# Repeated left operands in TensorE's products: the second matmul without its weight load

**Profiler page.** The page is one execution under the profiler, slowest core; times in us unless marked ns, Lnnn a source line. Parts: engine busy times, 40 slices in busy tenths (PEclk is TensorE's granted clock), DMA queues, the critical chain, the costliest instruction groups (busy, mean ns, idle before and its releaser), DMA issues.

```text
span 639.7 us, 24565 instructions; the slowest of 8 cores (614.2 to 639.7 us)
## 1 busy us (share of the span) xinstructions
PE 429.0 (67%) x10151; PEld 359.1 (56%) x10151; DVE 491.0 (77%) x867; ACT 285.9 (45%) x578; POOL 327.6 (51%) x618
## 2 busy tenths in 40 slices
PE   0000000000589998997989899989899989989985
PEld 0000000000277787786868778877787877878764
DVE  2679988889447886886868789777878977978853
ACT  0000000000157674674746576656656757657641
POOL 6000000000567786676666668684857776867710
PEclk9999999999869997998989899888989999989975
DMA  8999999999136989679595878895969987777563
GB/s 238 341 347 347 328 342 347 347 339 334 49 70 156 236 198 230 179 196 201 162 225 135 216 193 193 220 224 152 210 186 214 205 224 196 220 197 213 150 146 112
DMA packets 81875, 141.03 MB, mean 220 GB/s; under 512 B 9570, under 2 KB 58980, under 8 KB 75620
## 3 DMA queue, kind: packets, MB, share of 16 engines
q1 hardware_dynamic: 80640, 138.45, 78.1%
q10 hardware_dynamic: 1124, 1.01, 0.6%
HBM read 76.50 MB, written 25.17 MB: 159 GB/s over the span
## 4 chain that ended last, share of the span: by engine, by line
PE 57%; issue 7%; POOL 6%; DVE 1%; ACT 1%; POOLq 0%; ACTq 0%; DVEq 0%
PE ps L637 53%; PE ps L740 4%; POOL z_b L305 1%; POOL pooled_b L305 1%; POOL z_a L305 1%; POOL kl_a L336 1%; POOL scores L345 1%; POOL pooled_a L305 1%; DVE x_buf L537 0%; DVE folded_v L508 0%; DVE pl L531 0%; ACT folded_k L595 0%; ACT kv L588 0%; POOL k_b L340 0%; DVE kv L501 0%
## 5 line engine op out<-in xcount | busy, mean ns | idle before, releaser
L595 ACT ACTIVATE folded_k<-ps 128x1024 f32<-128x1024 f32 (+1 forms) x128 | 96.8, 808 | 121.0 <-PE ps L637 121.0
L477 DVE BATCH_NORM_STATS2 stats<-stat_x 128x6 f32<-128x512 f32 x192 | 116.5, 675 | 27.9 <-DMA stat_x<-stat_source 27.8
L581 ACT ACTIVATE kh_a<-pooled_a 128x128 f16<-128x128 f32 x64 | 19.9, 311 | 186.6 <-POOL pooled_b L305 186.4
L637 PE MATMUL ps<-ph,vw 96*128 96x64 f16 (+1 forms) x2048 | 92.9, 199 | 3.0 <-DVE pl L531 1.7
L637 PEld LDWEIGHTS ps<-ph,vw 96*128 96x128 f16 (+1 forms) x2048 | 78.2, 107 | 26.2 <-issue 24.0
L501 DVE SCALAR_TENSOR_TENSOR kv<-ps,kv 128x384 f16<-128x384 f32 x64 | 35.7, 558 | 72.4 <-ACT kv L588 72.4
L508 DVE TENSOR_TENSOR folded_v<-ps,folded_v 128x768 f16<-128x768 f32 (+1 forms) x128 | 87.4, 725 | 4.2 <-ACT folded_v L603 4.0
L637 PE MATMUL ps<-pl,vw 96*128 96x64 f16 (+1 forms) x1024 | 87.0, 198 | 0.0
L603 ACT ACTIVATE folded_v<-ps 128x768 f16<-128x768 f32 (+1 forms) x128 | 76.3, 648 | 14.4 <-PE ps L637 9.7
L349 POOL TENSOR_TENSOR rstd<-spread,power 128x2 f32<-128x2 f32 x1 | 0.7, 720 | 150.7 <-DVE spread L491 150.7
L637 PE MATMUL ps<-part,same_group 128*128 128x1 f32 x2 | 0.6, 363 | 115.1 <-DVE part L440 115.1
(11 more groups left out here) (106 smaller groups left out, 1091.3 us busy)
## 6 DMA issues: line engine op xcount, KB each, us to landing
stat_x<-stat_source SPq DMA_DIRECT2D x48, 1024.0 KB, 21.6
vw<-folded_v SPq DMA_DIRECT2D x384, 96.0 KB, 3.7
x_buf<-x SPq DMA_DIRECT2D x64, 384.0 KB, 5.9
y<-x_buf SPq DMA_DIRECT2D x64, 384.0 KB, 4.5
wkv<-Wkv ACTq DMA_DIRECT2D x1, 384.0 KB, 13.3
wq<-Wqt ACTq DMA_DIRECT2D x1, 256.0 KB, 17.0
wo<-Wo ACTq DMA_DIRECT2D x1, 192.0 KB, 8.7
out_bias<-out_bias_hl ACTq DMA_DIRECT2D x8, 0.4 KB, 6.2
```

The source lines that it names most:

```text
L477: last = nc.vector.bn_stats(stats[span][:, at:at + 6], stat_x[k][:, BN * b:BN * b + BN])
L581: nc.scalar.activation(kh_a[k][:], pooled_a[k][:], ACT.Copy)
L595: last = nc.scalar.activation(to, given, ACT.Copy)
L637: return nc.tensor.matmul(o, left, right, start=start, stop=stop, skip_group_check=True)
```

**Starting point.**

- time, median of 3 runs: 635.39 us (634.78 to 635.54)
- the profiled execution: its time, its span (slowest core): 641.4 us, 639.7 us
- spans of the eight cores in it: 614.2 to 639.7 us
- TensorE, products: busy, instructions: 429.0 us (67%), 10151
- TensorE, weight loads: busy, instructions: 359.1 us (56%), 10151
- VectorE / ScalarE / GpSimd busy: 491.0 (77%) / 285.9 (45%) / 327.6 us (51%)
- chain that ended last: TensorE 57%, "issue" 7%, GpSimd 6%
- TensorE, 195 to 625 us: idle put down to "issue": 29.3 us, 28 times, longest 2.9 us
- queue 8, instructions: 81 packets, 1.33 MB
- granted clock, mean, of the slowest core and of the one with the shortest span: 0.939 and 0.980

**Reference program.**

```python
WS, DR, HD, NHEAD, C = 8, 2, 32, 6, 192        # NQ = 64, NK = 16, SHIFT = 4
def _L0_conv_ref(x, Wq, bq, Wk, bk, Wv, bv, Wo, bo, rel_table):
    x = jnp.roll(x, (-SHIFT, -SHIFT), axis=(1, 2))
    xw = x.reshape(b, nh, WS, nw, WS, c).transpose(0, 1, 3, 2, 4, 5)
    xd = xw.reshape(b, nh, nw, DP, DR, DP, DR, c).max(axis=(4, 6))
    q = (xq @ Wq + bq); k = (xd @ Wk + bk); v = (xd @ Wv + bv)
    ...
    attn = jnp.einsum('hbwpc,hbwqc->hbwpq', q * scale, k) + bias[:, None, None]
    probs = jax.nn.softmax(jnp.where(mask, -jnp.inf, attn), axis=-1)
    out = jnp.einsum('hbwpq,hbwqc->hbwpc', probs, v)
    out = out @ Wo + bo
    ...
    return out
x = x + _L0_conv_ref(_gn(x), ...)
```

**Change tried.** Where two products in a row of terms have the same left operand, they are put next to each other (in the folds, with the other heads of the turn between them), and the second is issued by `mm_loaded` as a matmul instruction without its weight load: 3 in `keys_values`, 12 in `fold_keys`, 6 in `fold_values` and 16 in `attend`, 37 in a step. The order of the three terms changes in `keys_values`, `fold_values` and `attend`. The number of products stays the same.

```diff
--- before.py
+++ after.py
@@ -2,6 +2,7 @@
 import concourse.bass as bass
 from concourse import mybir
 from contextlib import ExitStack
+import math
 
 F32 = mybir.dt.float32
 F16 = mybir.dt.float16
@@ -636,6 +637,19 @@
 
                 return nc.tensor.matmul(o, left, right, start=start, stop=stop, skip_group_check=True)
 
+            def size_class(n):
+                return 32 if n <= 32 else 64 if n <= 64 else 128
+
+            def mm_loaded(o, left, right, start=False, stop=False):
+
+                tile = (size_class(left.shape[0]), size_class(math.prod(left.shape[1:])))
+                at = (left.start_partition(), o.start_partition())
+                return nc.tensor.add_instruction(mybir.InstMatmult(
+                    name=nc.get_next_instruction_name(), engine=mybir.EngineType.PE,
+                    ins=[nc.tensor.lower_ap(right), nc.tensor.lower_ap(left)], outs=[nc.tensor.lower_ap(o)],
+                    start_tensor_calc=start, stop_tensor_calc=stop, tile_size=tile, tile_position=at,
+                    bass_skip_group_check=True, ldweights=False))
+
             def of_scores():
                 return acc(P_S, WH * HK).rearrange("p (g k) -> p g k", g=WH)
 
@@ -652,7 +666,7 @@
                     pe.wait_ge(v_kv, n)
                 if n >= 5:
                     pe.wait_ge(v_y, n - 4)
-                operand = [(0, kh_a[k]), (1, kh_a[k]), (0, kl_a[k]), (2, k_b[k]), (3, k_b[k])]
+                operand = [(0, kh_a[k]), (0, kl_a[k]), (1, kh_a[k]), (2, k_b[k]), (3, k_b[k])]
                 for part in (1, 2, 0):
                     if part == 0 and n >= 2:
                         pe.wait_ge(v_max, n - 1)
@@ -661,7 +675,9 @@
 
                     first = part == 1 or part == 0 and n < 2
                     for step, (s, t) in enumerate(operand):
-                        last = mm(o, wkv16[:, s, cols], t[:], start=first and step == 0, stop=part == 1 and step == 4)
+                        times = mm_loaded if step == 1 else mm
+                        last = times(o, wkv16[:, s, cols], t[:], start=first and step == 0,
+                                     stop=part == 1 and step == 4)
                     if part != 1:
                         last = mm(o, key_bias16[:, cols], ones_rows[:], stop=True)
                 last.then_inc(p_kv, 1)
@@ -677,12 +693,13 @@
                 for turn in TURNS:
                     for part in range(2):
                         for step, (sw, sk) in enumerate(terms):
+                            times = mm_loaded if step == 1 else mm
                             for h in turn:
                                 rows = head_rows(h, 0)
                                 slot, at = (0, 0) if h < 4 else (2, 256)
-                                last = mm(acc(key_columns(h) + 128 * part, KEYS),
-                                          wq16[rows, slot + sw, 128 * part:128 * part + 128],
-                                          kv[rows, sk, at:at + KEYS], start=step == 0, stop=step == 2)
+                                last = times(acc(key_columns(h) + 128 * part, KEYS),
+                                             wq16[rows, slot + sw, 128 * part:128 * part + 128],
+                                             kv[rows, sk, at:at + KEYS], start=step == 0, stop=step == 2)
                 last.then_inc(p_fk, 1)
 
             def fold_values(n):
@@ -695,12 +712,13 @@
                 rows = head_rows(BIASED, CB)
                 mm(acc(value_columns(BIASED), C), ones_pairs[rows], out_bias[rows], start=True)
                 for turn in TURNS:
-                    for step, (sw, sk) in enumerate(terms):
+                    for step, (sk, sw) in enumerate(terms):
+                        times = mm_loaded if step == 1 else mm
                         for h in turn:
                             rows = head_rows(h, CB)
                             slot, at = (0, 128) if h < 4 else (2, 256)
-                            last = mm(acc(value_columns(h), C), kv[rows, sk, at:at + KEYS], wo16[rows, slot + sw],
-                                      start=step == 0 and h != BIASED, stop=step == 2)
+                            last = times(acc(value_columns(h), C), kv[rows, sk, at:at + KEYS], wo16[rows, slot + sw],
+                                         start=step == 0 and h != BIASED, stop=step == 2)
                 last.then_inc(p_fv, 1)
 
             def score_bias(n):
@@ -758,9 +776,10 @@
                         o = acc(P_O + NQ * g, NQ, slice(CB * half, CB * half + CB))
                         first = g == 0
                     cols = slice(0, CA) if part == 0 else slice(CA, C)
-                    for step, (s, t) in enumerate(((0, ph[k]), (1, ph[k]), (0, pl[k]))):
+                    for step, (s, t) in enumerate(((0, ph[k]), (0, pl[k]), (1, ph[k]))):
                         at = 128 * g + NQ * half
-                        last = mm(o, v[:, w, s, cols], t[:, at:at + NQ], start=first and step == 0, stop=step == 2)
+                        times = mm_loaded if step == 1 else mm
+                        last = times(o, v[:, w, s, cols], t[:, at:at + NQ], start=first and step == 0, stop=step == 2)
                 if part == 1:
                     last.then_inc(p_av, 1)
```

**Estimate beforehand.** The prediction took TensorE to bound the steps, with stalls and half clock as the loop's rest. From 635.4 us it took 5 us for loads and 5 us for stalls and half clock: 625 us, range 610 to 638.

**After the run.** New time over old: 0.9623, so faster.

The changed kernel takes 610.89 us (median of 4 runs, 608.68 to 614.69), the kernel before in the same job 635.46 us. The ratio is 0.9623, with a 95% interval of 0.9559 to 0.9687: 24.6 us faster.

The account below looks back on a forecast made before the run.

Parts of the forecast that it names:

- the term for the stalls: In the loop: 12% fewer instruction fetches cut stalls and half clock from 45 us by some 12%, 5 us or more.
- TensorE bounds the steps: In the loop: 64 undisturbed steps of 6.01 us are 385 of about 430 us; the other 45 are stalls and half clock.
- The time goes by the slowest core: Whole kernel: the slowest core has most stalls, so the gain could be some us larger, or vanish.
- The stalls are late fetches of instructions: TensorE's "issue" stalls, 29.3 us by the table, were taken for late instruction fetches on nearly full DMA engines.
- Direct saving of 0.08 us a step: In attend and the folds: loads cost at most about 2 ns a product; a third to a half saved, 5 us.
- The rival, that products without a load would no longer run side by side in the folds: In the folds: 18 products serialise, 0.7 to 1 us a step; even half makes 660 us; chance of slower 0.11.

**Why the prediction was right in direction and wrong in size.**

The forecast was 625 us, in a range of 610 to 638 us; it came to 610.89 us, at the edge of the range, with 24.6 us gained where 10 were expected. The step that failed is the term for the stalls: it priced the number of fetches alone, 12% of 45 us or 5 us, where gaps at block ends and half clock fell by some 39%. The main cause of the 24.6 us: TensorE uses up its instructions, which arrive in blocks of 256, faster than the next block can always be fetched, and 37 instructions fewer in a step make a block last longer. The gaps at the ends of such blocks (over 0.4 us between the starts of two instructions, summed over the steps, median of the eight cores) fell from 35.2 to 21.5 us a core and the time at half clock from 15.4 to 9.5 us, while a step without a stall stayed at 6.0 us. When 37 instructions a step were added to the changed kernel, nearly all in its densest stage and with no load among them, the gaps were back at 37.2 us and the ratio to the kernel before at 0.9915 (0.9857 to 0.9974), where the change alone has 0.9623.

1. **TensorE bounds the steps, and the rest of the loop is stalls of "issue" and the half clock behind them: right.** The loop of the median core was 426.5 us and became 408.1 us. Of these 18.4 us, 13.7 are gaps at block ends and 3.0 the half clock (half of 5.9 us). About 1.7 us are not assigned. Another 2.7 us were gained behind the loop (from the start of the last step's scores to the end 19.8 us before, 17.1 us after), where a gap at a block end went, too, and the half clock came later on most cores. The time goes by the slowest core, and the prediction had said that this could make the gain some us larger: the remaining 3.5 of the 24.6 us are not in the median core of the two profiles.

2. **The stalls are late fetches of instructions: right.** Long stalls resume 256 instructions, or a multiple, after one another (29 of 34 on the slowest core), in 87% of cases 1.2 to 1.8 us after a 16 KB packet of the instruction queue has ended. The Trainium skill, Advanced Engine Details and Errata, section ISA Cache, has "Cache line size: 16KB → 256 instructions"; by the packets of 16384 bytes and the distances of 256, the trace agrees.

3. **Direct saving of 0.08 us a step, 5 us in all: wrong, it is at most 0.01 us a step, under 1 us in all.** The small gap between products, 29 ns against 26.7 ns of columns, was put down to loads. It is the same 29 ns with every third load gone: three products in 0.09 us before and after, a step without a stall 6.01 and 6.00 us. (The "some 80" products of attend and the folds are 102, which does not change this.) A gap beside a hidden load is not yet the load's. The Trainium skill, TensorE: Matmul & The Clock Gate, section Back-to-back issue gap, gives about 81 ns a product for pairs of load and product at 128 columns, which would make loads costly here. This trace has 55 to 56 ns in keys_values, near the 53 ns of the columns, and so it is the measurement that decides.

4. **Stalls and half clock fall in proportion, 12% or 5 us: this is the step that failed.** The gaps at block ends fell by 39% and the half clock by 38%. The prediction had said itself that "the instructions already fetched last longer", but priced only the number of fetches. A stall is what is left of a fetch when the block before it is used up. Blocks went from 4.90 to 5.38 us while, before the change, a fetched block became usable (the end of its packet and the 1.48 us behind it) 4.7 us after the previous block end in the median, and later than 5.7 us in a quarter of the cases. Half a microsecond in the middle of that spread takes away many stalls and shortens the others. This step from the two spreads to the 39% is an argument; no run sets it apart. 9 block ends fewer of 78 are the smaller part: the stalled share of them fell from 30 of 78 to 20 of 69.

5. **What an instruction is worth depends on where it stands: not foreseen.** Leaving out only the 16 loads of attend, the densest use of instructions beside the folds, gave the ratio 0.9691, so 3.1 of the 3.8 points, and 8.2 of the 13.7 us of gaps, with 43% of the instructions. Adding 37 instructions without loads to wide products gave back 1.5 points and 8.3 us of gaps; adding them almost all to the dense fold_keys gave back 2.9 points and all of the gaps, with a step only 0.03 us longer. There they made a denser stretch than the kernel before has: of its 18 blocks a core that lasted under 4.4 us 94% were followed by a gap, where the kernel before has 16 with 39%. So the runs show that instructions without a load bring such stalls back, and not what each of the 37 was worth where it stood.

6. **The rival, that products without a load would no longer run side by side in the folds: didn't happen.** The step would have been 0.7 to 1 us longer; it is 6.00 us.

The new order of the terms plays no part: with it and all loads kept the ratio was 1.0036 (0.9998 to 1.0075). For the loads themselves little is left: with the instructions added in fold_keys, the last 0.9 points to 1 are some 5 us, and the stretch behind the loop accounts for 3.7 of them (16.1 us against 19.8 us), while the loop was as long as before (427.8 against 426.5 us). A run that puts an instruction without a load at each of the 37 places did not settle it: its ratio was 1.0011, but its step had become 0.25 us longer, 16 us in all, by the cutting of products. Open is what a fetch waits for. With 44.5 MB of the 138.45 MB of data taken out, all in the steps, the gaps of the kernel before fell only to 19.9 us, so crowding of the DMA engines is part of it and not all, and the change still gained 15 us (613.52 against 598.47 us). I had forecast at most 6 us for that pair.

**What to carry to other kernels.**

Where TensorE runs small products without a gap and "issue" stalls stand in its waits, number its instructions in the trace: if the stalls are 256 apart or a multiple, as here 29 of 34 were, the instruction stream is the limit. Then a dropped instruction can be worth far more than its busy time, as it was here, and it is the excess of fetch time over block time that has to be priced, not the count of fetches. A change that leaves the undisturbed step as it is may still move the time, here by 3.8%. And an instruction meant as a filler has to be measured for its own price first: two of the fillers tried here, narrow loads, doubled the time of the kernel.

**What the runs showed of the hardware.**

- A tile of 32 columns between tiles of 64 to 128 in the same rows cost TensorE some 0.22 us in attend: three products took 0.38 us instead of 0.16 us at the same granted clock of 0.50, whether the narrow load had a product of its own (kernel 1265 us) or not (1498 us). The granted clock stayed near 0.58 over these whole runs.
- Cutting a product in two, the second half without a load, cost next to nothing at 128 columns and more (undisturbed step 6.00 to 6.03 us with 37 cuts). With 16 of the cuts in products of 64 columns the step was 0.25 us longer.
- The half clock was a second price of stalls: the steps of the eight cores held 36 stretches at 0.50 before and 19 after, and the one shown after follows 2.97 us of idle time.
